# Key projections and taps head by head around the key read, two output products between the scans, and moved SBUF-only operations, in a fused gated-delta attention and expert layer

**Trace summary.** The page is one execution under the profiler, slowest core; times in us unless marked ns, Lnnn a source line. Parts: engine busy times, 40 slices in busy tenths (PEclk is TensorE's granted clock), DMA queues, the critical chain, the costliest instruction groups (busy, mean ns, idle before and its releaser), DMA issues.

```text
span 2772.3 us, 93544 instructions
## 1 busy us (share of the span) xinstructions
PE 2287.3 (83%) x36510; PEld 1667.4 (60%) x36542; DVE 2009.7 (72%) x3853; ACT 1354.9 (49%) x3607; POOL 1153.8 (42%) x1143
## 2 busy tenths in 40 slices
PE   4644999999967978878797888879798888978887
PEld 4543999999934555646465564646455464655546
DVE  6663232322348888888888888898888988888885
ACT  0001444443436556554655645565565556566553
POOL 3773444444432533425252433535243343524323
PEclk9997999999988999999999999999999999999998
DMA  5673222222210101010110101011010101101010
GB/s 171 203 241 121 74 72 72 71 74 70 70 28 22 32 14 31 16 38 9 36 33 14 30 16 38 7 38 33 12 33 15 39 6 38 31 15 32 15 29 10
DMA packets 105642, 135.04 MB, mean 49 GB/s; under 512 B 39360, under 2 KB 78816, under 8 KB 105056
## 3 DMA queue, kind: packets, MB, share of 16 engines
q0 software_dynamic: 23552, 61.38, 7.3%
q1 hardware_dynamic: 62448, 40.55, 5.7%
q10 hardware_dynamic: 19312, 28.33, 2.9%
HBM read 76.18 MB, written 54.00 MB: 47 GB/s over the span
## 4 chain that ended last, share of the span: by engine, by line
PE 31%; issue 14%; DVE 13%; ACT 10%; POOL 3%; DMA 1%; POOLq 0%; DVEq 0%; SPq 0%; ACTq 0%; PEldq 0%
PE att_psA L973 10%; PE att_psC L973 6%; DVE att_cv L1407 4%; PE att_psS L1127 4%; ACT att_vr L1282 3%; PE att_psS L1095 2%; PE att_psS L987 2%; DVE att_lanes L1473 2%; DVE att_lane_t L1471 2%; ACT att_W L1304 2%; ACT att_cv L1230 1%; ACT att_ktok L1271 1%; PE att_psC L1056 1%; PE att_psC L1079 1%; PE att_psA L1016 1%
## 5 line engine op out<-in xcount | busy, mean ns | idle before, releaser
L1407 DVE SCALAR_TENSOR_TENSOR att_cv<-att_psA,att_cw,att_cv 128x508 f32<-128x508 f32 (+2 forms) x660 | 460.5, 733 | 57.2 <-ACT att_cv L1230 57.2
L973 PE MATMUL att_psA<-att_xt,att_wqkv 128*128 128x512 f32 x880 | 417.5, 618 | 79.1 <-DMA att_xt<-xn_cols 44.9
L1693 POOL TENSOR_TENSOR att_Sd<-att_S,att_mst 128x1024 f32<-128x1024 f32 x128 | 243.6, 1903 | 542.0 <-DVE att_S L1500 542.0
L973 PEld LDWEIGHTS att_psA<-att_xt,att_wqkv 128*128 128x128 f32 x880 | 162.6, 195 | 277.0 <-issue 191.3
L1095 PE MATMUL att_psS<-att_W,att_ktok 128*128 128x128 f32 x2048 | 257.7, 279 | 34.4 <-ACT att_W L1304 26.0
L1095 PEld LDWEIGHTS att_psS<-att_W,att_ktok 128*128 128x128 f32 x2048 | 242.0, 193 | 49.6 <-ACT att_W L1304 34.0
L734 PE MATMUL moe_psHT<-moe_xT,moe_w1s 128*128 128x128 f32 x2176 | 267.5, 276 | 0.0
L744 PE MATMUL moe_psY<-moe_w,moe_hT 128*128 x1088 | 257.2, 379 | 0.0
L734 PEld LDWEIGHTS moe_psHT<-moe_xT,moe_w1s 128*128 128x128 f32 x2176 | 256.2, 193 | 0.2
L701 DVE TENSOR_TENSOR moe_y<-moe_psY,moe_b2b 128x256 f32<-128x256 f32 x136 | 57.8, 425 | 271.1 <-PE moe_psY L744 271.1
L675 ACT ACTIVATE moe_hT<-moe_psHT,moe_b1T 128x128 f32<-128x128 f32 x544 | 155.5, 369 | 201.1 <-PE moe_psHT L734 201.1
(11 more groups left out here) (243 smaller groups left out, 4512.6 us busy)
## 6 DMA issues: line engine op xcount, KB each, us to landing
expert_out<-moe_y POOLq DMA_DIRECT2D x136, 128.0 KB, 2.0
route_x_in<-in_L_attn_x_dram SPq DMA_DIRECT2D x64, 128.0 KB
xn_rows<-route_xn ACTq DMA_DIRECT2D x16, 512.0 KB, 3.6
xn_cols<-route_xnT ACTq DMA_DIRECT2D x16, 512.0 KB, 3.2
moe_w<-in_L_ffn_W_dram ACTq DMA_DIRECT2D x2, 4096.0 KB, 24.2
att_xt<-xn_cols SPq DMA_DIRECT2D x16, 512.0 KB, 4.3
att_xr<-in_L_attn_x_dram SPq DMA_DIRECT2D x64, 128.0 KB
out_dram<-att_xr SPq DMA_DIRECT2D x256, 32.0 KB, 1.7
```

The lines of the kernel that those rows point to most:

```text
L973: last = MM(pair_bank(m, j)[:, h, :], wqkv[:, c, (2 * j + h) * P:(2 * j + h + 1) * P], xt[:, c, :], start=(c == 0), stop=(c == DC - 1))
L1407: V.scalar_tensor_tensor(out=late, in0=by_lane(src[:, h, :])[:, :, 0:LT - d], scalar=cw[:, 2 * j + h, TAPS - 1 - d:TAPS - d], in1=late, op ...
L1693: G.tensor_tensor(new, old, bc(mst[:, par, c, 4 + 2 * two:6 + 2 * two, :], 3, DV), op=ALU.mult).then_inc(s["sd_done" if two else "sd_half" ...
```

**Starting point.**

| what | before |
|---|---|
| median of 3 runs (range) | 2779.17 us (2775.62 to 2781.93) |
| profiled execution, time | 2773.97 us |
| its span in the profile | 2772.3 us |
| TensorE matmul busy | 2287.3 us, 83% |
| VectorE busy | 2009.7 us, 72% |
| ScalarE busy | 1354.9 us, 49% |
| GpSimd busy | 1153.8 us, 42% |

**Computes.**

```python
def short_conv(x, w):                 # causal, 4 taps, per channel
    xp = jnp.pad(x, ((0, 0), (Kc - 1, 0), (0, 0))).transpose(0, 2, 1)
    y = lax.conv_general_dilated(xp, w[:, None, :], (1,), 'VALID', feature_group_count=w.shape[0])
    return jax.nn.silu(y.transpose(0, 2, 1))
def step(S, inp):                     # gated_delta_rule, one token
    q_t, k_t, v_t, g_t, b_t = inp
    S = S * jnp.exp(g_t)[..., None, None]
    u = (v_t - jnp.einsum('bhk,bhkv->bhv', k_t, S)) * b_t[..., None]
    S = S + jnp.einsum('bhk,bhv->bhkv', k_t, u)
    o_t = jnp.einsum('bhk,bhkv->bhv', q_t, S)
    return (S, o_t)
...
q = short_conv(x @ Wq, conv_q).reshape(Bx, Tx, H, DK)
k = short_conv(x @ Wk, conv_k).reshape(Bx, Tx, H, DK)
v = short_conv(x @ Wv, conv_v).reshape(Bx, Tx, H, DV)
o = gated_delta_rule(q, k, v, g, beta)
gv = (x @ Wg).reshape(Bx, Tx, H, DV)
o = o * lax.rsqrt(jnp.mean(o * o, axis=-1, keepdims=True) + EPS) * norm_w
o = o * jax.nn.silu(gv)
return o.reshape(Bx, Tx, H * DV) @ Wo
...
x = x + attention(xn) + experts(xn)
```

**Patch.** The key pairs 1 to 3 of the next group are projected a head at a time: the first head behind the second half of the state update, the second head behind the next chunk's key read, where a whole pair stood ahead of that read. Their first taps on ScalarE and taps on VectorE go head by head as well, and the correction of a row's first three tokens comes ahead of the taps where it came behind them. The output products of chunks 0 and 1 leave the scan for the stretch between two scans, with a buffer and a bank of their own. Key pair 0 still goes whole; value pair 4 is projected behind the keys' products instead of ahead of them. VectorE's additions of the experts' rows move from the end of a chunk to the place between its first taps (not in the last chunk), and GpSimd's halo and decay sums are moved. `ks` and `osq` share one buffer.

```diff
-passing = sb("passing", [P, 2, HV]); ks, osq = passing[:, 0], passing[:, 1]
+ks = sb("ks", [P, HV])[:, :]; osq = ks
...
-oT = sb("oT", [P, VC, P]); yb = sb("yb", [P, GROUP, 2, D]); xr = sb("xr", [P, GROUP, D])
+oT = sb("oT", [P, 3, VC, P]); yb = sb("yb", [P, GROUP, 2, D]); xr = sb("xr", [P, GROUP, D])
...
+def out_bank(c):
+    return pE[:, 0:D] if c >= 2 else pB[:, 0, D * c:D * c + D]
+def outs_made(m, c):
+    return GROUP * m + (c if m == NG - 1 else (c + 2) % GROUP) + 1
...
     def project(m, j):
-        if j == 0:
+        project_head(m, j, 0)
+        project_head(m, j, 1)
+    def project_head(m, j, h):
+        if j < KP and m and j > 1 and h == 0:
+            wait(pe, "tap", TAP_OPS * (PAIRS * m + j - 1) + TAPS)
+        elif j < KP and m and j:
+            wait(pe, "taps_done", PAIRS * m + j)
+        elif h == 1:
+            pass
+        elif j == 0:
             pe.wait_ge(xt_loaded, 16 * m + 16)
             wait(pe, "taps_done", PAIRS * m)
         elif j < KP:
...
-        for h in range(2):
-            for c in range(DC):
-                last = MM(pair_bank(m, j)[:, h, :], wqkv[:, c, (2 * j + h) * P:(2 * j + h + 1) * P], xt[:, c, :], start=(c == 0), stop=(c == DC - 1))
+        for c in range(DC):
+            last = MM(pair_bank(m, j)[:, h, :], wqkv[:, c, (2 * j + h) * P:(2 * j + h + 1) * P], xt[:, c, :], start=(c == 0), stop=(c == DC - 1))
         last.then_inc(s["proj_ready"], 1)
...
     def out(m, c):
         n = GROUP * m + c
         wait(pe, "oT_done", n + 1)
-        wait(pe, "s_done", n + (2 if c + 1 < GROUP else 1))
-        wait(pe, "fin_done", n)
+        if c >= 2:
+            wait(pe, "s_done", GROUP * (m + 1))
+            wait(pe, "fin_done", outs_made(m, c) - 1)
+        else:
+            wait(pe, "ktok_done", 2 * GROUP * (m + 1) + (4 if m < NG - 1 else 0))
         for j in range(VC):
-            last = MM(pE[:, 0:D], oT[:, j, :], wo[:, j, :], start=(j == 0), stop=(j == VC - 1))
+            last = MM(out_bank(c), oT[:, min(c, 2), j, :], wo[:, j, :], start=(j == 0), stop=(j == VC - 1))
         last.then_inc(s["wo_ready"], 1)
...
         keys(f, par, 1)
+        project(f, 4)
...
         values(f, 3)
+        if m is not None:
+            out(m, 0)
+            out(m, 1)
         norms(f, 1)
         read_keys(f, par, 0)
         project_gate(f, 2)
         norms(f, 2)
+        project_gate(f, 3)
         queries(f, par, 0)
         queries(f, par, 1)
-        project_gate(f, 3)
...
         for c in range(GROUP):
             if c:
                 read_keys(m, par, c)
-            if c >= 2:
-                out(m, c - 2)
+                if more:
+                    project_head(f, c, 1)
+            if not more and c == 3:
+                out(m, 0)
+                out(m, 1)
             if c == 0:
                 read_queries(m, 0)
                 norms(m, 3)
                 if more:
                     project(f, 0)
             solve(m, c)
+            if c in (1, 2):
+                tokens(m, par, c + 1, 0)
             if c:
                 read_queries(m, c)
-            if c in (1, 2):
-                tokens(m, par, c + 1, 0)
             apply_state(m, c, 0)
             apply_scores(m, par, c)
             if more and c == 0:
...
             if c in (1, 2):
                 tokens(m, par, c + 1, 1)
             apply_state(m, c, 1)
+            if more and c < 3:
+                project_head(f, c + 1, 0)
             if c:
                 turn(m, c - 1)
             if more and c == 3:
                 decays(f, 1)
-            if more:
-                project(f, c + 1)
         if more:
...
+    def tap3_head(m, j, h):
+        wait(act, "proj_ready", 2 * (PAIRS * m + j) + h + 1)
+        if h == 0:
+            wait(act, "silu_done", PAIRS * m + j - 1)
+            wait(act, "k_halo", m + 1)
+        tail = A(tails[:, 2 * j + h, :, :], by_lane(pair_bank(m, j)[:, h, :])[:, :, LT - 3:LT], ACT.Copy)
+        if h == 1:
+            tail.then_inc(s["tails_done"], 1)
+        A(conv(j)[:, h, :], pair_bank(m, j)[:, h, :], ACT.Copy, scale=cw[:, 2 * j + h, TAPS - 1:TAPS]).then_inc(s["tap3_done"], 1)
...
             if c == 0:
                 read(m, par, 0)
-            if more:
-                tap3(f, other, c)
+            if more and c == 0:
+                tap3(f, other, 0)
+            elif more:
+                tap3_head(f, c, 0)
             spread(m, c)
             if c in (1, 2):
                 tokens(m, par, c + 1, 0)
+            if more and c:
+                tap3_head(f, c, 1)
...
+    def head_correction(m, j, a, b, add):
+        head = pair_by_lane(conv(j))[:, a:b, :, 0:3]
+        V.tensor_tensor(head, head, corr[:, 2 * j + a:2 * j + b, :, :], op=ALU.add).then_inc(s["tap"], add)
+    def tap(m, j, h, d):
+        late = by_lane(conv(j)[:, h, :])[:, :, d:LT]
+        last = V.scalar_tensor_tensor(out=late, in0=by_lane(pair_bank(m, j)[:, h, :])[:, :, 0:LT - d], scalar=cw[:, 2 * j + h, TAPS - 1 - d:TAPS - d],
+                                      in1=late, op0=ALU.mult, op1=ALU.add)
+        last.then_inc(s["taps_done" if h == 1 and d == TAPS - 1 else "tap"], 1)
...
     def taps(m, par, j):
         i = TAP_OPS * (PAIRS * m + j)
-        wait(dve, "tap3_done", PAIRS * m + j + 1)
-        dst, src = conv(j), pair_bank(m, j)
+        wait(dve, "tap3_done", 2 * (PAIRS * m + j) + 2)
+        wait(dve, "k_halo" if j < KP else "vq_halo", m + 1)
+        head_correction(m, j, 0, 2, 2)
+        yield
         for d in range(1, TAPS):
             for h in range(2):
-                if d > 1:
-                    wait(dve, "tap", i + 2 * (d - 2) + h + 1)
-                late = by_lane(dst[:, h, :])[:, :, d:LT]
-                V.scalar_tensor_tensor(out=late, in0=by_lane(src[:, h, :])[:, :, 0:LT - d], scalar=cw[:, 2 * j + h, TAPS - 1 - d:TAPS - d],
-                                       in1=late, op0=ALU.mult, op1=ALU.add).then_inc(s["tap"], 1)
+                wait(dve, "tap", i + 2 if d == 1 else i + 2 + 2 * (d - 2) + h + 1)
+                tap(m, j, h, d)
                 yield
-        wait(dve, "k_halo" if j < KP else "vq_halo", m + 1)
-        wait(dve, "tap", i + TAP_OPS)
-        head = pair_by_lane(dst)[:, :, :, 0:3]
-        V.tensor_tensor(head, head, corr[:, 2 * j:2 * j + 2, :, :], op=ALU.add).then_inc(s["taps_done"], 1)
+    def head_taps(m, j, h):
+        i = TAP_OPS * (PAIRS * m + j) + 4 * h
+        wait(dve, "tap3_done", 2 * (PAIRS * m + j) + h + 1)
+        wait(dve, "k_halo", m + 1)
+        head_correction(m, j, h, h + 1, 1)
         yield
+        for d in range(1, TAPS):
+            wait(dve, "tap", i + d)
+            tap(m, j, h, d)
+            yield
...
         values_first = taps(f, par, 4)
         if m is not None:
             scale_out(m, 3)
-        for _ in range(2):
-            next(values_first)
         keys(f, par, 0)
         keys(f, par, 1)
         def others():
+            for _ in range(4):
+                next(values_first)
+                yield
...
             yield from taps(f, par, 9)
+            if m is not None:
+                out(m, 0)
+                yield
+                out(m, 1)
+                yield
...
-            if c >= 2:
-                out(m, c - 2)
-            fill = taps(f, 1 - par, c) if more else iter(())
+            if not more and c == 3:
+                out(m, 0)
+                out(m, 1)
+            if not more:
+                fill, fill_late = iter(()), iter(())
+            elif c == 0:
+                fill, fill_late = taps(f, 1 - par, 0), iter(())
+            else:
+                fill, fill_late = head_taps(f, c, 0), head_taps(f, c, 1)
             if c == 0:
                 queries(m, par, 0)
                 queries(m, par, 1)
                 query_norms(m)
             for _ in range(2):
                 next(fill, None)
+            if c < 3:
+                expert_rows(m, c)
+            next(fill, None)
+            if c < 3:
+                expert_rows_2(m, c)
             if c:
                 scale_out(m, c - 1)
+            next(fill, None)
+            apply_state(m, c, 0)
             for _ in range(2):
-                next(fill, None)
-            apply_state(m, c, 0)
+                next(fill_late, None)
             apply_scores(m, c)
             for _ in fill:
                 pass
+            for _ in fill_late:
+                pass
             apply_state(m, c, 1)
             squares_sum(m, c)
-            expert_rows(m, c)
-            expert_rows_2(m, c)
+            if c == 3:
+                expert_rows(m, c)
+                expert_rows_2(m, c)
...
             squares(m, c)
+            if more and c == 2:
+                decay_sums(f, 1 - par, 1)
             if c < 3:
                 read(m, par, c + 1, 1)
             elif more:
                 read(f, 1 - par, 0, 1)
             factor(m, c)
-            if more and c == 0:
+            if more and c == 3:
                 value_query_halo(f)
```

(50 more changed lines are left out.)

**Predicted.** The prediction took the attention scan to be bound by the serial path through the state. Net 5.5 us a group over 15 groups plus 3 us in the last made 85 us: 2779 - 85 = 2694 us, range 2658 to 2738.

**Outcome.** Change in run time: -2.8%.

The changed kernel takes 2700.61 us (median of 4 runs, 2696.33 to 2706.66) against 2780.55 us for the kernel before: a ratio of 0.9719, 95% interval 0.9704 to 0.9735, or 78 us (74 to 82) less. The profiled execution took 2702.62 us; its span is 2700.9 us, 71.4 us under the span before.

A forecast was written before the change was run, and what follows sets the result against it.

The forecast's parts named there:

- price for a row's waiting: VectorE's first experts' row at a chunk's end: about 1.26 us of its 1.74 us is waiting for GpSimd's state decay.
- The chunk's bound: Scan chunk: about 12 us of VectorE's work, nearly 1 us for the key read; not much under 13 to 14 us.
- the 13.3 us that all moved pieces sum to: Most a scan could gain: 3 x 1.85 (half projections) + 2 x 1.99 (output products) + 3 x 1.26 us (experts' rows).
- the chunk of 17.00 us: Time between two key reads in the kernel before, 1897.63 - 1880.63, read from one stretch of VectorE's timeline.
- One us was to be given back: Between scans: two output products, 1.99 us each, fit TensorE's waits in part, VectorE has two more additions; 1 us lost.
- The prediction's net: Scan gain of 6 to 7 us less 1 us: 5.5 us a group over 15 groups, plus 3 us in the last.
- The way to the other side: Strongest case against: GpSimd's decay, late second heads and delayed first key read eat the gain, near 2790 us; slower 0.08.
- corrections held up by GpSimd behind the state's first half: Head corrections, behind the first state update, wait for GpSimd's decay, 1.90 us in each of three chunks, as do the taps.
- late second heads: In the scan, ScalarE delivers the second heads late; no size of its own given.
- a later first key read: Output products between scans delay the next scan's first key read on TensorE by 2 x 1.99 us.

**Why the prediction was right, and where a term was off.**

The forecast was 2694 us, 85 us less; measured were 2700.6 us, 78 us less by the ratio.

**The main cause.** In three chunks of each scan VectorE now starts on the key read 2.1 to 2.9 us earlier, because TensorE and VectorE both reach that point earlier. The scan is serial through the state, and before the change chunks 1 to 3 began with two arrivals at one point: TensorE's key read, behind a whole projected pair of 3.70 us, and VectorE, behind its experts' rows. The two came within a microsecond of each other (VectorE waited 0.94 us). The change moved both: half the pair went behind the key read, into the time in which TensorE waits for the residual, and the rows went ahead of the state update, where GpSimd leaves VectorE alone. From key read to key read chunk 1 fell from a mean of 15.6 to 13.5 us, and chunk 2, which an output product left as well, from 16.2 to 13.4 us. With the second half of the pair alone put back ahead of the key read, the kernel took 2764.98 us, 64 us of the gain lost. With the rows alone put back it took 2754.31 us, 54 lost. With the output products alone put back it took 2727.48 us, 27 lost. These make 145 us where the medians differ by 80: the parts do not add, and for the pair and the rows the reason is that the later of two arrivals decides. It shows in VectorE's time from the state update of chunk 0 to that of chunk 3, a mean of 47.3 us before, of which 6.1 were marked as waits. With the rows moved alone the waits grew to 11.3 us and the length stayed at 47.2. After the whole change it was 40.1 us with 5.9 of waits; with the second half of the pair put back, 44.1 us with 10.0.

**VectorE's busy time misleads.** It fell by 94 us, more than the time did. But with the rows moved alone, in the kernel before, it fell by 71 us and the time stayed (2780.22 us); VectorE waited 3.13 us instead of 0.94 for the key read. The prediction's price for a row's waiting, 1.74 - 0.48 = 1.26 us, was right, and so was counting it only within a chunk's bound, not as a gain by itself. The Trainium skill's page "SBUF — State Buffer" (section "SBUF: two separate sides") says that a VectorE operation with two SBUF inputs and a GpSimd operation that reads SBUF exclude each other for a whole instruction. The trace agrees: the row takes 1.74 to 1.76 us beside GpSimd's decay and 0.48 us elsewhere.

**The chunk's bound.** The prediction expected 13 to 14 us a chunk, from about 12 us of VectorE's work and nearly a microsecond of waiting; 13.4 us was measured. Of these, 11.4 us were work and 2.0 us were marked as waits: 0.8 for the key read, as expected, and 1.0 for the state, which the prediction did not count. Six to seven us less a scan was the forecast, half of the 13.3 us that all moved pieces sum to. The half was a guess under that bound, not a sum of its own, and the chunk of 17.00 us that it started from was a slow one (mean 16.2). It came out nearly right: from the state update of chunk 0 to that of chunk 3 the means fell by 2.1 + 2.2 + 2.9 + 0.1 = 7.2 us.

**Between the scans.** One us was to be given back, for two products and two additions there. From the last state update to the inversion's last transpose the mean grew by 0.95 us.

**The term that was mis-sized.** The prediction's net, the 6 to 7 us of the scan less the 1 us between the scans, was 5.5 us a group; 4.6 was measured, and for the last group 2.2 where it had 3. What it lacked is the stretch from the end of the inversion to the state update of chunk 0, 1.6 us longer a group, for which it had no term; that the scan gave a little more than forecast hid part of this in the total. The moved output products are stored late; the load of the residual rows waits for those stores; and the load of the next group's columns stands behind it on SyncE's queue, 5.8 us after its own condition is met in one group's trace. TensorE then waited for the columns, as it had before, but later, and projected at a lowered clock: in the 14 groups whose rows are whole the pair took 4.4 to 6.7 us, a mean of 5.8, where before it took 3.70 in 10 of 13. With the products back in the scan chunk 0 fell from 13.3 to 11.5 us. With the columns' load alone put first VectorE's wait for the first tap of that pair fell from a mean of 2.53 to 0.22 us, which shows the queue's order as its cause, but the kernel gained only some 9 us more (2691.28 us): an early projection left TensorE idle until the inversion ended, and in 7 of 15 groups the first half of the state update behind it took 3.5 to 3.8 us instead of 2.05, at a granted clock of 0.50 to 0.56. The inversion also grew by 0.9 us; that GpSimd's work now met it there is read from the trace and was not tested by a run.

**The way to the other side** that the prediction named was corrections held up by GpSimd behind the state's first half, late second heads, and a later first key read. The corrections took 0.16 us there (at 1832.81, 0.17 us ahead of GpSimd's start at 1832.98): they start first. The taps behind them took 0.75 us each, and VectorE's marked waits in these chunks are for the key read, the state and the queries' product (0.30 us there), none for the second heads. The first key read of a scan was never waited for. None of the three decided.

Not tried: the corrections ahead of the taps, and the value pair behind the keys' products, each by itself. Before, a pair's projection waited 0.47 us for the previous pair's correction; after, the first head follows the state update without a wait. What that earlier start is worth was not measured alone.

**What to carry to other kernels.**

In a serial scan, look for the point where two engines meet at the start of a step, and note how far apart they arrive: moving the later one alone gains no more than that distance, moving the earlier one alone gains nothing, and so the two must be moved together. Put work whose result is not needed soon into the time in which its engine waits for another's answer, cut small enough to fit. When an output moves later, follow its store and everything behind it in the same queue: a load far from the change may now stand behind it.

**What was not expected of the hardware.**

TensorE's clock took back part of what an earlier load gave: 1.04 of 2.31 us a group. After a wait of 5.08 us the granted clock over the next 7 us was 0.50, the 1.2 GHz level, and the first half of the state update took 3.78 us instead of 2.05. In the 7 groups with a slow update TensorE had waited 2.0 to 5.1 us for the inversion just before; in the other 8 it had waited less, and the update took 2.05 us at full clock. The Trainium skill's page "TensorE: Matmul & The Clock Gate" (section "Part 1: The HAM clock gate") says that the lower level is the default and that activity lifts it. By that, work moved ahead of a wait leaves TensorE idle in the wait, and what follows it can run slow; this trace agrees, with the numbers above.

A tiny operation can wait as long as a large one: before the change the correction of 24 elements a partition took 1.03 us in chunk 0 of one group, where GpSimd was squaring the output (1.04 us), and 0.18 us in most other places.
